# Counting both search rows on ScalarE in every third step of the up phase

## The edit

In the up phase (q < 2), in steps j = 2, 5, ..., 29, ten of the 31 of each pair, VectorE's count of row 1 is left out, and ScalarE counts row 1 right after row 0, as soon as row 1's candidate is there. VectorE waits for ScalarE's second count in its place and compares it with 0, since Sign sums to below minus above. The other steps, and all the pairs searched after the up phase, are as before; the semaphore counts are worked out by `act_counts`.

```diff
+def both_on_act(q, j):
+    return q < 2 and j % 3 == 2
+
+def act_counts(q, j):
+    return q * (NBITS + 1) + j + 1 + sum(both_on_act(p, i) for p in range(q + 1) for i in range(NBITS if p < q else j + 1))
...
             def count(q, j, junk):
                 act.wait_ge(cand_ready[0], q * (NBITS + 1) + j + 1)
-                junk_free(act_count, q * (NBITS + 1) + j + 1)
+                n, both = act_counts(q, j), both_on_act(q, j)
+                junk_free(act_count, n - both)
                 nc.scalar.activation(junk, a_row[0], ACT.Sign, scale=-1.0, bias=cand[:, 0:1].bitcast(FP32),
                                      accum_out=cnt[:, 0:1]).then_inc(act_count, 1)
+                if both:
+                    act.wait_ge(cand_ready[1], q * (NBITS + 1) + j + 1)
+                    junk_free(act_count, n)
+                    nc.scalar.activation(junk, a_row[1], ACT.Sign, scale=-1.0, bias=cand[:, 1:2].bitcast(FP32),
+                                         accum_out=cnt[:, 1:2]).then_inc(act_count, 1)
...
             def search_step(q, j, junk):
-                dve.wait_ge(cand_ready[1], q * (NBITS + 1) + j + 1)
-                second = step.add(nc.vector.tensor_scalar(junk, a_row[1], cand[:, 1:2].bitcast(FP32), None,
-                                                          ALU.is_lt, ALU.add, accum_out=cnt[:, 1:2]))
+                both = both_on_act(q, j)
+                if not both:
+                    dve.wait_ge(cand_ready[1], q * (NBITS + 1) + j + 1)
+                    second = step.add(nc.vector.tensor_scalar(junk, a_row[1], cand[:, 1:2].bitcast(FP32), None,
+                                                              ALU.is_lt, ALU.add, accum_out=cnt[:, 1:2]))
                 bit = float(2 ** (NBITS - 1 - j))
-                dve.wait_ge(act_count, q * (NBITS + 1) + j + 1)
+                dve.wait_ge(act_count, act_counts(q, j) - both)
                 flipped = [step.add(nc.vector.tensor_scalar(flip[:, 0:1], cnt[:, 0:1], 0.0, bit, ALU.is_ge, ALU.mult))]
-                dve.wait_ge(dve_steps, second)
-                flipped.append(step.add(nc.vector.tensor_scalar(flip[:, 1:2], cnt[:, 1:2], DROPPED - 0.5, bit,
+                if both:
+                    dve.wait_ge(act_count, act_counts(q, j))
+                else:
+                    dve.wait_ge(dve_steps, second)
+                flipped.append(step.add(nc.vector.tensor_scalar(flip[:, 1:2], cnt[:, 1:2],
+                                                                0.0 if both else DROPPED - 0.5, bit,
                                                                 ALU.is_ge, ALU.mult)))
...
                     then(nc.vector.tensor_scalar(flip[:, k:k + 1], n, DROPPED - 0.5, None, ALU.is_le))
-                    dve.wait_ge(act_count, (q + 1) * (NBITS + 1))
+                    dve.wait_ge(act_count, act_counts(q, NBITS))
```

## The computation

```python
def _L0_attn_ref(x, w_gate, w_up, w_down):
    s = jax.nn.silu(jnp.einsum('bsh,ih->bsi', x, w_gate))      # I = 2752
    k = int(K_FACTOR * I)                                      # K_FACTOR = 0.5
    _, idx = jax.lax.top_k(-jnp.abs(s), k)                     # the k smallest |s| of each token
    s = s with s[idx] = 0
    s = s * jnp.einsum('bsh,ih->bsi', x, w_up)
    return jnp.einsum('bsi,hi->bsh', s, w_down)
...
x = x + _layernorm(_L0_attn_ref(_layernorm(x), ...))
x = x + _layernorm(_L0_ffn_ref(_layernorm(x), ...))
```

## Where the time went without the edit

| | |
|---|---|
| median of 3 runs | 2948.87 us (2943.77 to 2952.8) |
| profiled execution, its own time | 2945.67 us |
| its span | 2943.9 us |
| mean granted TensorE clock | 0.985 |
| PE busy | 2842.5 us (97%) |
| VectorE busy | 2031.8 us (69%) |
| ScalarE busy | 1263.9 us (43%) |
| GpSimd busy | 218.1 us (7%) |
| chain that ended last, by engine | PE 80%, DVE 9%, DMA 5%, ACT 3%, issue 2%, POOL 1% |

### Its profile

One profiled execution on the slowest core, in us unless ns is written; L12 is line 12 of the kernel. 1 busy time (PEld: TensorE's weight loads), 2 busy tenths in 40 slices (PEclk: granted clock), 3 DMA queues, 4 the chain that ended last, 5 costly groups with the idle time before them and its releaser, 6 DMA issues.

```text
span 2943.9 us, 45318 instructions
## 1 busy us (share of the span) xinstructions
PE 2842.5 (97%) x19848; PEld 1967.4 (67%) x19848; DVE 2031.8 (69%) x2766; ACT 1263.9 (43%) x1289; POOL 218.1 (7%) x201
## 2 busy tenths in 40 slices
PE   7999999899889999999999999999999999999998
PEld 5666666566556786446898544899744589854477
DVE  7668777789779685888788598878589884221102
ACT  4333434785674462456354436626244642011100
POOL 1000000223223100000000000000000000000000
PEclk9999999999999999999999999999999999999999
DMA  5566776645545534332343333243424224223232
GB/s 205 157 239 235 255 249 224 244 163 194 186 153 212 198 114 166 131 119 104 155 158 136 152 129 120 98 175 129 192 86 153 108 111 173 83 101 115 86 118 97
DMA packets 83110, 458.04 MB, mean 156 GB/s; under 512 B 6880, under 2 KB 29664, under 8 KB 57056
## 3 DMA queue, kind: packets, MB, share of 16 engines
q1 hardware_dynamic: 66016, 393.27, 36.8%
q0 software_dynamic: 16896, 61.87, 5.5%
HBM read 347.11 MB, written 108.00 MB: 155 GB/s over the span
## 4 chain that ended last, share of the span: by engine, by line
PE 80%; DVE 9%; DMA 5%; ACT 3%; issue 2%; POOL 1%; SPq 0%; ACTq 0%; DVEq 0%; POOLq 0%
PE psum L1170 77%; DMA wgu_dram<-weights 2%; PE psum L1160 2%; DVE search_rows L933 1%; ACT y_rows L605 1%; DMA su_dram<-y_rows 1%; DMA search_rows<-s_dram 1%; DMA rows<-in_wg_a 1%; DVE weights L817 1%; DVE junk L933 1%; DVE rows L870 1%; DVE rows L886 1%; DVE rows L871 1%; DVE weights L878 0%; DVE rows L878 0%
## 5 line engine op out<-in xcount | busy, mean ns | idle before, releaser
L1170 PE MATMUL psum<-weights,transposed 128*128 128x256 f16 (+2 forms) x14592 | 1850.9, 290 | 27.4 <-ACT y_rows L599 19.9
L1170 PEld LDWEIGHTS psum<-weights,transposed 128*128 128x128 f16 (+1 forms) x14592 | 1435.8, 99 | 430.7 <-ACT y_rows L599 21.3
L1170 PE MATMUL psum<-transposed,weights 128*128 128x512 f16 (+1 forms) x4608 | 922.1, 364 | 23.3 <-DVE transposed L794 13.7
L1170 PEld LDWEIGHTS psum<-transposed,weights 128*128 128x128 f16 x4608 | 454.0, 99 | 489.2 <-issue 24.6
L605 ACT ACTIVATE junk<-search_rows,candidates 128x2752 uint8<-128x2752 f32 x192 | 496.0, 2583 | 242.5 <-DVE candidates L943 205.1
L933 DVE TENSOR_SCALAR_CACHE_REDUCE junk<-search_rows,candidates 128x2752 uint8<-128x2752 f32 x186 | 572.3, 3077 | 4.5
L1084 DVE SCALAR_TENSOR_TENSOR y_rows<-psum,hb_scales,y_rows 128x512 f32<-128x512 f32 x88 | 66.0, 750 | 310.1 <-PE psum L1170 310.0
L599 ACT ACTIVATE y_rows<-psum,unscales 128x344 f32<-128x344 f32 x256 | 134.9, 541 | 255.4 <-PE psum L1170 248.4
L605 ACT ACTIVATE y_rows<-search_rows,candidates 128x2752 uint8<-128x2752 f32 x64 | 165.4, 2584 | 66.8 <-DVE candidates L943 44.6
L933 DVE TENSOR_SCALAR_CACHE_REDUCE search_rows<-search_rows,candidates 128x2752 uint8<-128x2752 f32 x62 | 190.8, 3077 | 1.8
L702 ACT ACTIVATE y_rows<-psum,unscales 128x512 f32<-128x512 f32 x88 | 59.6, 677 | 299.4 <-PE psum L1170 299.4
(11 more groups left out here) (115 smaller groups left out, 1460.9 us busy)
## 6 DMA issues: line engine op xcount, KB each, us to landing
weights<-wgu_dram SPq DMA_DIRECT2D x44, 2048.0 KB, 8.0
weights<-wda_dram SPq DMA_DIRECT2D x16, 2816.0 KB, 11.0
weights<-wdb_dram SPq DMA_DIRECT2D x16, 2816.0 KB, 9.5
s_dram<-y_rows POOLq DMA_DIRECT2D x32, 688.0 KB, 7.8
search_rows<-s_dram SPq DMA_DIRECT2D x16, 1376.0 KB, 8.1
weights<-s_dram SPq DMA_DIRECT2D x32, 688.0 KB, 4.9
su_dram<-y_rows POOLq DMA_DIRECT2D x32, 688.0 KB, 7.3
rows<-su_dram SPq DMA_DIRECT2D x16, 1376.0 KB, 11.1
```

The costliest lines, as they stand in the source:

```text
L1170: last = nc.tensor.matmul(PS[:, 4 + bank, at:at + width], lhs(hx, hw, kb, m), rhs(hx, hw, kb, m), start=n == 0, stop=n == 3 * blocks - 1)
```

## A guess before measuring

The prediction took ScalarE to be the engine with less room in the up phase's searches: some 7 us of new stalls in the first pair and 18 in the second, 25 us in all, give 2974 us, range 2955 to 3002.

## Measured

Run time went up by 0.99%.

The changed kernel takes 2974.22 us (median; 2973.6 to 2975.12), the kernel before 2947.08 us over the runs of both series: a ratio of 1.0099, 95% interval 1.0086 to 1.0111, or 27.1 us more. In all that follows one execution is left out, 5401.61 us at a granted clock of 0.741 with the change in the first pair alone, since it fell in a slow state.

A forecast was written before the change was run, and what follows sets the result against it.

The forecast's parts named there:

- the main reason: Up phase's two search stretches: ScalarE, not VectorE, has less room; the change puts 55.5 us more on it.
- the split over the two searches: New stalls in the up phase: some 7 us in the first pair, 18 in the second, 25 us in all.
- the freed VectorE time is lost in waiting: Changed search steps: 61.5 us leave VectorE, but in program order it can't run past the chain, 2.4 us longer per step.
- PE pays through ScalarE: Between 450 and 1050 us, nearly all PE waits for is ScalarE's: 14.5, 10.2 and 6.0 us before the change.
- that ScalarE fills up: Search windows: 8.4 us more ScalarE work per 50 us, 41.27 becoming 49.7 and 45.39 becoming 53.8.
- the longer chain: Changed steps: both counts one after the other, 5.5 us in place of 3.1, 2.4 more; ten are 24 us a pair.
- the four PSUM banks as 14 us of room: Up phase: the four banks let PE run ahead of ScalarE's evacuation by about 14 us.
- The other side: End of a search: VectorE's lateness holds the row loads; freed counts remove about 12 us, giving 2937 us; faster 0.08.

## Looking back

### Why the prediction was right, and where its steps were wrong

The forecast was 2974 us, 25 us slower; the kernel went from 2947.08 to 2974.22 us, ratio 1.0099 (1.0086 to 1.0111). The time was right, the main reason was half right, and the split over the two searches was wrong: 7 and 18 us were forecast and about 20 and 10 measured, so that the total came so close is luck.

**The main cause.** The search became longer, and PE is tied to it through ScalarE. A step needs both engines, each waits for the other's result, and ScalarE evacuates PSUM and makes sums of squares between its counts in program order. With both counts on ScalarE, a step with nothing else between its parts takes 5.8 us in place of 3.6 while VectorE stands idle for 5.2, and the searches grew from 166.2 and 166.7 us to 187.1 and 180.2, 34.4 together. PE's waits for ScalarE grew from 30.7 to 55.5 us, and the phase ended 30.3 us later. There was next to no slack to take this up: the ten changed steps of the first search grew by 24.4 us, and the search by 20.9. (That a search before was as long as the 47 products beside it, 165 us, doesn't show this, for ScalarE can't run ahead of products that it has yet to evacuate: with ten other steps cut short on both engines the first search still took 165.7 us.)

**Right: the freed VectorE time is lost in waiting.** The prediction said that VectorE can't run past the longer step. VectorE was relieved of 61.6 us and waited 89.6 us more for ScalarE's counts.

**Right: PE pays through ScalarE.** Of the 24.8 us of added waits, 15.3 are for the sums of squares of the down weights (10.2 to 25.5) and 9.9 for evacuations (14.5 to 24.4), less 0.4 for the third kind. That the first are so many has to do with which steps were changed: by the kernel's order an added count stands right ahead of a sum of squares of the down weights at products 6, 33 and 85, in all three places where these meet a search. Other steps might have had another price; no run tried them.

**Wrong: that ScalarE fills up.** The prediction held ScalarE to be the engine with less room and added 8.4 us of work to each 50 us, to 49.7 and 53.8 of 50. The windows that it went by don't bear that out for the whole stretch: in the two searches before, VectorE was busy for 140.0 and 141.1 us, ScalarE for 135.4 and 127.5. These are the two windows after:

```profile
600.00:650.00 50.00, 43.95 (x301) 28.94 (x298) 32.12 (x52) 45.19 (x43) 11.69 (x6) 1.00 0.47 171
...
800.00:850.00 50.00, 45.84 (x298) 29.82 (x296) 30.41 (x56) 48.25 (x45) 12.44 (x7) 0.93 0.69 241
```

ScalarE (the fourth engine column) was busy for 45.19 and 48.25 us, because the whole stretch became longer; over the two searches it was busy for 161.1 of 187.1 and 153.2 of 180.2 us. Twenty counts added on ScalarE with nothing waiting for them cost 29.3 us; but 2.4 us added to each of the same 20 steps on VectorE, with ScalarE's work as before, cost 30.9 us, and VectorE's 20 counts taken away alone gained 13.6 us. Neither engine was the one that bound: the loop through both was. The Trainium skill's page "Perfetto Trace Analysis", in "Optimizing Scalar/DVE Operations", says that when DVE is saturated, offloading some work to Scalar may make sense. Here VectorE was busy for 41.73 us of 50, ScalarE for 41.27, neither saturated, so the advice's condition was not met, and the offload cost 27.1 us.

**Mis-sized: the longer chain.** Ten steps of 2.4 us were to add 24 us a pair. A step with nothing between its parts did grow by 2.2 us, and the ten changed steps by 24.4 us in the first search, but by only 11.3 in the second. There three of the ten, long before from other work of the engines between their parts (12.45, 10.40 and 8.90 us), took 3.01 us less, 0.47 less and 0.03 more. The searches grew by 20.9 and 13.5 us. Nor did the forecast's 25 us follow from the 48 us of the two pairs; the share that PE would lose was put in without working.

**Wrong: 7 us in the first pair and 18 in the second.** After product 65 PE was 20.4 us late, and the second search added about 10. With the change in the first pair alone the kernel took about 18 us more (ratio 1.0061, 1.0044 to 1.0078). The prediction counted on the four PSUM banks as 14 us of room in which PE runs ahead. PE did not have it, for two reasons.

First, PE lost 16.6 us by product 49, inside the first search, and mostly not for want of a bank: behind products 9 and 35 it needs ScalarE's sums of squares of the down weights for a tiny matmul, and can't pass that however many banks are free. The waits there were 7.39 us and none before the change (first two lines, kernel before), 10.46 and 6.83 after it (the second of these is the third line). That is 9.9 us more, beside 2.4 us of waits for evacuations up to there:

```profile
545.32 0.59 PE L1240 MATMUL psum<-down_bounds,y_rows 128*128 128x2 f32 x2 [7.39 <-ACT y_rows L567]
638.74 0.28 PE L1240 MATMUL psum<-down_bounds,y_rows 128*128 128x2 f32 x2
...
653.22 0.59 PE L1262 MATMUL psum<-down_bounds,y_rows 128*128 128x2 f32 x2 [6.83 <-ACT y_rows L577]
```

Second, what room there is was already spent at the handover between the pairs: the second pair's rows are loaded only after the first pair's masks, and from the last candidates of the first search to the first of the second 60.0 us pass before the change and 59.8 after it. The chain of waits in the changed kernel, in order of time (start, us, what), shows the end of the masks, the row load, and the first work of the second pair:

```profile
742.80 5.96 DVE search_rows L997
...
748.78 5.74 DVE junk L998
754.52 3.01 DVE weights L833
...
758.39 11.78 DMA search_rows<-s_dram
...
770.20 1.59 DVE search_rows L944
```

ScalarE, in program order, is by then waiting for the second pair's first candidate (18.80 us in one wait, 19.41 before the change) and no longer evacuates. PE waited 12.0 us there before the change, and waits about as long after it:

```profile
774.36 4.96 PE L1192 MATMUL psum<-weights,transposed 128*128 128x344 f16 x24 [11.30 <-ACT y_rows L609]
```

So the handover passes on what the first search is late: it ends 21.6 us later, and behind it product 65 is 20.4 us late.

**The other side.** The strongest way in which the change could have gained was that VectorE's lateness holds PE, worth 12 us. That price was real: with the 20 counts left out and nothing in their place the kernel took 2933.38 us, 13.6 less. The change lost all the same, since the counts came back on the other engine of the same loop.

**With slack.** With ten other steps of each pair cut to 64 values, the change cost 13.5 us (2934.0 to 2947.51), and nothing up to product 33. This supports that the missing slack is the cause of one half. The half that stayed begins with the sum of squares behind product 35; of PE's waits there, those for the sums of squares of the down weights grew from 6.4 to 15.6 us, those for evacuations from 11.4 to 13.3.

**Open.** How much of the 27.1 us is ScalarE's added work and how much is the longer step was not told apart: each alone costs as much as the whole change, and with the relief of 13.6 us they don't add up (29.3 + 30.9 - 13.6 = 46.6), since both lengthen the same loop. No run started the sums of squares ahead of the added counts, so what an earlier place for them would save is not shown. What delays the last part of the first search in the kernel with the cut steps was not followed further.

### What to carry to other kernels

Where two engines work in turn on one chain and one of them also empties PSUM, busy shares don't tell which has room. Ask what a move does to the length of one round, not to the sum on each engine. That the chain is as long as the work beside it (here 166 us with 165) doesn't settle whether it has slack, since an engine that serves both in program order ties their lengths together. Lengthen some steps and shorten others: here 2.4 us more in ten steps a pair cost 30.9 us, and ten steps cut short gained 11.7. A move that takes two parts from side by side to one after the other lengthens the round even where the new engine is the faster one (2588 ns for 3077). Look for work with a near deadline that stands behind the added piece in program order, and for a handover where PE already waits: behind it lateness passes on nearly undiminished.

### What the runs showed of the hardware

The sum of the prediction had no term for TensorE's clock, and the 128x344 matmuls took 6.8 us more in the changed kernel. Behind a wait, in the changed kernel's timeline of PE (start, us, matmuls):

```profile
548.89 0.59 PE L1262 MATMUL psum<-down_bounds,y_rows 128*128 128x2 f32 x2 [10.46 <-ACT y_rows L577]
549.34 5.89 PE L1192 MATMUL psum<-weights,transposed 128*128 128x344 f16 x20
554.74 15.54 PE L1192 MATMUL psum<-weights,transposed 128*128 128x344 f16 x104
```

Behind the idle 10.46 us, 20 matmuls took 5.89 us, 295 ns each, at a granted clock of 0.50 (549 to 555 us); the next 104 took 15.54 us, 149 ns each, at 1.00 (555 to 570 us). The mean granted clock of the span fell from 0.985 to 0.982. The Trainium skill's page "TensorE: Matmul & The Clock Gate", in "What's actually happening", gives the array two speeds, 1.2 and 2.4 GHz; the factor of two in these rows agrees.
